# Projections regrouped in pairs, and their moves out of PSUM shared by part number

## The edit

It gives the fills other slots. Slot C loses all but V0 and RK: V4, V5, QK0 and QK4 leave it. Slots A and B get two projections each, except for slot B of q = 1, which keeps one value projection and XT. Turn q = 0 goes from five projections to four and q = 3 from four to five. And a QK or V part is moved out by VectorE if its number is odd and by ScalarE if it is even, where before VectorE moved what stood in A and B and ScalarE what stood in C. Per unit VectorE goes from eleven such moves to eight and ScalarE from five to eight.

```diff
     due = {
-        0: {"A": [("V", 1)], "B": [("V", 2), ("V", 3)], "C": [("V", 4), ("V", 5)]},
-        1: {"A": [("V", 6)], "B": [("V", 7)]},
+        0: {"A": [("V", 1), ("V", 2)], "B": [("V", 3), ("V", 4)]},
+        1: {"A": [("V", 5), ("V", 6)], "B": [("V", 7)]},
         2: {}, 3: {},
     }[q]
     ahead = {
         0: {},
-        1: {"B": [("XT", 0)], "C": [("QK", 0)]},
-        2: {"A": [("QK", 1)], "B": [("QK", 2), ("QK", 3)], "C": [("QK", 4)]},
-        3: {"A": [("QK", 5)], "B": [("QK", 6), ("QK", 7)], "C": [("V", 0)]},
+        1: {"B": [("XT", 0)]},
+        2: {"A": [("QK", 0), ("QK", 1)], "B": [("QK", 2), ("QK", 3)]},
+        3: {"A": [("QK", 4), ("QK", 5)], "B": [("QK", 6), ("QK", 7)], "C": [("V", 0)]},
     }[q]
 def on_vector(when, part):
 
-    return part % 2 == 1 if when is None else when in "AB"
+    return part % 2 == 1
```

## What the kernel has to compute

```python
def attention(xn, ctx):                       # cross attention
    qh = heads(xn @ Wq.T) * 64 ** -0.5
    kh, vh = heads(ctx @ Wk.T), heads(ctx @ Wv.T)
    p = softmax(einsum('bqhd,bkhd->bhqk', qh, kh))
    return einsum('bhqk,bkhd->bqhd', p, vh).reshape(b, q, 1024) @ Wo.T + bo

x = x + tanh(g_xattn) * attention(layernorm(x), ctx)
logits = layernorm(x) @ router_w.T            # 8 experts, top 2 per token
g = sigmoid(top2(logits)); g = g / (sum(g) + 1e-10)
x = x + tanh(g_ffn) * sum_e g_e * ((silu(xt @ w_gate[e]) * (xt @ w_up[e])) @ w_down[e])
```

## The kernel as it stood

| | |
|---|---|
| time, median of 3 | 672.86 us |
| the profiled execution | 673.06 us, span 671.3 us |
| TensorE matmul busy | 613.8 us (91%) |
| VectorE busy | 509.3 us (76%) |
| ScalarE busy | 398.2 us (59%) |
| GpSimd busy | 283.0 us (42%) |
| 250 to 300 us of the span | TensorE 48.20, VectorE 40.98, ScalarE 32.24 us busy of 50 |

### One profiled run, no edit

The page is one execution under the profiler, slowest core; times in us unless marked ns, Lnnn a source line. Parts: engine busy times, 40 slices in busy tenths (PEclk is TensorE's granted clock), DMA queues, the critical chain, the costliest instruction groups (busy, mean ns, idle before and its releaser), DMA issues.

```text
span 671.3 us, 17379 instructions
## 1 busy us (share of the span) xinstructions
PE 613.8 (91%) x4803; PEld 534.9 (80%) x4804; DVE 509.3 (76%) x1479; ACT 398.2 (59%) x1553; POOL 283.0 (42%) x565
## 2 busy tenths in 40 slices
PE   3799999999999999999999999999996989989981
PEld 3688888888978888888988888888985878778861
DVE  4787878788878787887878787887887565666656
ACT  2467666676665766666765667666764556555540
POOL 4661324334242535243342525343232664556752
PEclk9999999999999999999999999999998999999996
DMA  8400000000010000000000102000002232253396
GB/s 231 134 18 1 17 9 25 11 25 16 16 32 0 32 8 24 8 24 8 24 26 6 32 0 63 8 8 8 10 25 58 73 84 68 79 134 92 86 263 198
DMA packets 48472, 33.25 MB, mean 50 GB/s; under 512 B 5416, under 2 KB 45488, under 8 KB 48432
## 3 DMA queue, kind: packets, MB, share of 16 engines
q1 hardware_dynamic: 39152, 21.10, 11.8%
q0 software_dynamic: 4608, 9.51, 4.2%
q10 hardware_dynamic: 4672, 2.17, 1.2%
HBM read 19.03 MB, written 13.73 MB: 49 GB/s over the span
## 4 chain that ended last, share of the span: by engine, by line
PE 47%; DVE 24%; issue 14%; POOL 7%; DMA 3%; ACT 2%; DVEq 1%; SPq 1%; POOLq 1%; ACTq 0%
PE ob L957 8%; PE pj L861 6%; PE pj L863 4%; PE pj L862 4%; PE pj L1058 4%; PE sa L934 4%; DVE p_buf L1273 3%; DVE neg_maxb L1265 3%; POOL sorted_rows L604 2%; DVE qkT L1188 2%; DVE x_all L1214 2%; PE ta L945 1%; DVE xcT_lo L1191 1%; POOL rs L519 1%; DVE v L1188 1%
## 5 line engine op out<-in xcount | busy, mean ns | idle before, releaser
L604 POOL DMA_INDIRECT sorted_rows<-rows,slot x64 | 65.6, 1025 | 169.3 <-DVE rows L1158 150.4
L714 ACT ACTIVATE p_buf<-sa,neg_maxa 128x128 f32<-128x128 f32 x256 | 90.5, 366 | 77.2 <-DVE neg_maxa L1265 74.8
L656 POOL DMA_INDIRECT results<-y,places x80 | 77.8, 973 | 52.0 <-issue 28.2
L714 ACT ACTIVATE p_buf<-sb,neg_maxb 128x128 f32<-128x128 f32 x256 | 92.7, 404 | 0.0
L934 PEld LDWEIGHTS sa<-qkT 64*128 64x128 f32 x512 | 62.5, 189 | 17.0 <-issue 11.2
L934 PE MATMUL sa<-qkT 64*128 64x128 f32 x512 | 74.9, 287 | 0.8 <-DVE qkT L1188 0.8
L934 PE MATMUL sb<-qkT 64*128 64x128 f32 x512 | 74.9, 287 | 0.0
L1188 DVE COPY v<-pj 128x512 f32<-128x512 f32 x80 | 54.5, 687 | 20.8 <-PE pj L863 20.2
L861 PE MATMUL pj<-wvo_hi,xcT_lo 128*128 128x512 f32 x128 | 61.3, 479 | 8.9 <-DVE v L1188 5.7
L957 PE MATMUL ob<-v,pT_buf 128*128 128x128 f32 x512 | 64.6, 280 | 3.0 <-ACT pT_buf L722 2.9
L957 PEld LDWEIGHTS ob<-v,pT_buf 128*128 128x128 f32 x512 | 60.7, 194 | 5.1 <-issue 3.8
(11 more groups left out here) (204 smaller groups left out, 1767.6 us busy)
## 6 DMA issues: line engine op xcount, KB each, us to landing
xt<-sorted_rows SPq DMA_DIRECT2D x80, 65.0 KB, 1.9
qkT<-results SPq DMA_DIRECT2D x16, 256.0 KB, 4.0
x_in<-in_x SPq DMA_DIRECT2D x16, 128.0 KB, 2.1
c_in<-in_ctx SPq DMA_DIRECT2D x16, 128.0 KB, 2.5
out<-qkT ACTq DMA_DIRECT2D x8, 256.0 KB, 2.6
results<-y,places POOLq DMA_INDIRECT x80, 2.3
sorted_rows<-pad_rows SPq DMA_DIRECT2D x2, 520.0 KB, 5.5
sorted_rows<-pad_rows SPq DMA_DIRECT2D x16, 65.0 KB
```

Source lines behind the costliest of these rows:

```text
L604: nc.gpsimd.indirect_dma_start(sorted_rows[n], bass.IndirectOffsetOnAxis(slot[:, us, b, k:k + 1], axis=0), rows[:, us * UB + b, k, :], Non ...
L656: nc.gpsimd.indirect_dma_start(results, bass.IndirectOffsetOnAxis(places[:, r:r + 1], axis=0), y[:, r, :], None)\
L714: op = nc.scalar.activation(p_buf[:, c, par, i * P:(i + 1) * P], s_ps[c][:, i * P:(i + 1) * P], ACT.Exp, bias=neg_max[c][:, i:i + 1], scal ...
```

## Forecast, written ahead of the run

TensorE was taken as the bound (busy 48 to 49 of every 50 us in attention), with ScalarE now holding three turns. Turns of 7.8, 7.9, 7.5 and 8.3 make 31.5 against 30.6 us; 0.9 times 16 adds about 14: 686 us, range 666 to 700.

## Timing with the edit

Slower: a run takes 3.5% more time than it did.

The changed kernel takes 697.29 us (median of four, 696.21 to 699.47) against 674.43 us before (median of four, 672.77 to 676.22): a ratio of 1.035, interval 1.032 to 1.039, some 23 us slower. Further on, the ratios of the other kernels are to the kernel before as it was measured beside them, 672.9 to 673.8 us.

What follows compares the result with a forecast made beforehand.

Steps and rivals of the forecast that it cites:

- Direction and stage: Whole kernel: slower, chance 0.75, about 14 us more from the attention stage, with start and tail unchanged.
- the projections behind the weighing had hidden the exponentials: Attention turns before the change: projections fill TensorE's time until the exponentials are through, hiding a loop of 6 to 6.8 us.
- a turn with five projections would be held by TensorE: Fourth turn of each unit: it now has five projections, and TensorE holds it at 8.3 us.
- the size of the turns: Four turns of a unit: about 7.8, 7.9 and 7.5 us held by ScalarE, 8.3 by TensorE; 31.5 against 30.6.
- 3.4 us until sa's exponentials start: Turns of V1, V2 and of V5, V6: the first exponentials begin about 3.4 us after the scores, behind ScalarE's copy.
- 3.8 for ScalarE's round: Each turn: ScalarE needs 3.8 us from the first exponential on sa to the end of the last on sb.
- 0.5 for one more copy: Turns of V1, V2 and of V5, V6: a further ScalarE copy adds 0.5 us to the exponentials' time.
- The sum itself: Whole kernel: 0.9 us per unit times 16 units is about 14 us more, given as 686 us.
- ScalarE's own loop: Attention turns: scores wait for both exponentials of the turn before; 6 to 6.8 us, hidden behind TensorE before the change.
- TensorE's waits for a free bank would go: Attention stage: TensorE's bank waits, about 0.5 us each, vanish but turn into waits for exponentials.
- ScalarE's copies as the culprit: Attention turns: ScalarE now copies ahead of sa's and again ahead of sb's exponentials, making three turns 7.8, 7.9 and 7.5 us.
- Relieves an engine that is not the bound: Per unit, three copies of sixteen move from VectorE (687 ns) to ScalarE (586 ns); VectorE is not the bound.

## Afterwards

### Why the prediction missed the size

**Direction and stage: right.** Slower was forecast, by 13 us to 686 us, from the attention stage alone. The kernel lost 23 us, 697.3 against 674.4, all of it there: the last scores of the stage start 24.6 us later and what follows is 1.5 us shorter.

**The main cause: right in kind, and shown for 18 of the 23 us.** The prediction said that the projections behind the weighing had hidden the exponentials, and that a turn with five projections would be held by TensorE. The change took V5 and QK4 out of the slot behind the weighing and put them ahead of the turning in later turns. (It also took out V4 and QK0; with V4 instead of V5 back, and QK4, the kernel took 688.4 us, and QK0 was put back in no run.) With both back there, and ScalarE moving what stands in that slot as before, but all other pairs and the rest of the new sharing kept, the kernel took 679.2 us. That is 18 us less than the changed kernel. QK4's place is 9 of them (697.0 to 687.8 us with V5 already back): in the last turn of the changed kernel TensorE waits only 0.20 us, for the rows of X2T, and the turn grew from 7.67 to 8.45 us, while behind the weighing of the third turn the same projection cost 0.26 us. The other 9 come only when V5 is back and ScalarE, not VectorE, moves it (687.8 to 679.2 us). V5 back with VectorE moving it gave nothing (697.0 us); it also left V6 alone in its slot, and these two effects were not taken apart.

**The failed step: the size of the turns.** The prediction set the four turns at 7.8, 7.9, 7.5 and 8.3 us, 31.5 in all. In the changed kernel they measure 7.94, 8.27, 7.47 and 8.45, 32.13 in all. The missing 0.63 us, times 16 units, are 10 us, nearly all of the 11 by which 686 was short. The terms given for the first two turns, 3.4 us until sa's exponentials start, 3.8 for ScalarE's round and 0.5 for one more copy, add up to only 7.7 us, less than the 7.8 and 7.9 it gave; the 0.24 us from the end of the last exponential to the next scores has no term of its own. (The sum itself, 672.9 and 14, gives 687 and not 686.)

More than half of the missing time is the second turn. The prediction gave its exponentials the same start as the first turn's, 3.4 us after the scores. They start 3.3 us after them in the first turn and 3.7 in the second. The chain that ended last shows why:

```profile
294.18 1.52 ACT p_buf L714 x8
295.73 0.19 DVE rdenb L1271
...
296.55 0.61 DVE rows L1123 x2
297.16 0.14 issue
297.30 0.30 PE pj L896
297.60 0.23 PE pj L861
```

The late exponentials on sb hold VectorE's last normalization, the normalized rows stand behind it in VectorE's list, and X2T, the small product that transposes those rows, stands at the head of TensorE's slot A. The scores began at 295.84 and took 1.1 us, so X2T waited 0.3 to 0.4 us and both projections behind it with it; then V6's copy and the exponentials came late as well. With V4 and QK4 back behind the weighing X2T waited no more, and the second turn fell from 8.27 to 7.89 us, the 7.9 of the prediction. The prediction had only ScalarE's own loop and left out the way from late exponentials over VectorE to the next turn. The Trainium skill, "PSUM — Partial Sum Buffer", section "Engine vs sequencer instructions", says that the queues of ScalarE and VectorE are strict FIFO and that matmuls keep program order. The trace agrees: with V5 and QK4 back and VectorE's copy of V5 ahead of the rows, X2T waited 0.65 us for them; with that copy on ScalarE, next to nothing.

The first turn was 0.14 us longer than forecast, and there the step that failed is that TensorE's waits for a free bank would go. Those for a bank with queries or keys did (4.1 us between 60 and 480 us of the span before, none after); V3's wait for V1's move by VectorE stayed (5.7 us before, 5.5 after). It now holds up V4, whose copy stands inside ScalarE's round:

```profile
292.01 0.50 PE L861 MATMUL pj<-wvo_hi,xcT_lo 128*128 128x512 f32 x1 [0.72 <-DVE v L1188]
```

```profile
293.70 0.59 ACT L703 COPY v<-pj 128x512 f32<-128x512 f32 x1 [0.29 <-PE pj L863]
```

From the start of sa's exponentials to the end of sb's ScalarE took 4.7 us in this turn, where the prediction had 3.8 and 0.5.

**ScalarE's copies as the culprit: only partly right.** The prediction laid the loss on copies standing ahead of the exponentials. With the new slots and VectorE moving all of slots A and B the kernel took 699.6 us, no less. With the old slots and only the sharing by part number it took 682.9 us, 9 us more than before. The trace of that kernel lays its longer second turn (7.78 us, 7.42 before) on VectorE, not on ScalarE: the copy of V5, now VectorE's, stands ahead of the normalized rows, and X2T waits 0.2 to 0.3 us for them, which it did not before; the old slots with only that copy back on ScalarE were not run. On the new slots the sharing costs nothing more: with VectorE's list long, the rows are late (second turn 8.82 us), with ScalarE's list long, the exponentials are (8.27 us).

**"Relieves an engine that is not the bound": right.** VectorE lost 30 us of work, and the kernel became no faster by it. The third turn, forecast at 7.5 us and held by ScalarE, measured 7.47, and its scores wait for the exponentials; the fourth, forecast at 8.3 us and held by TensorE, measured 8.45.

**What stays open.** 6 of the 23 us are left at 679.2 us. The middle units hold some 2.7 of them (30.83 us, 30.66 before), mainly in the third turn, which has QK0 beside its four projections of before and is 0.22 us longer; the second, without QK0, is only 0.09 us shorter. The second projection of the pairs and V6's copy ahead of the exponentials lie on the chain that ended last there, but no run weighs them one by one. Nor is the second turn divided cleanly between the wait of X2T and the depth of its pair: with V4 and QK4 back behind the weighing X2T no longer waited and the turn was 0.38 us shorter, but the kernel's 688.4 us is no more than QK4's own 9 us below 697.3, and sa's exponentials still started 3.3 us after the scores, 2.0 before the change.

### What to carry to other kernels

A place in an in-order list is worth what the engine would have waited there. Before moving independent work, find the places where the bound engine waits for others (here behind the weighing) and leave the work in them; moved to a turn that is full, it costs its length. And follow a delay on one engine through the next in-order list to what stands at the head of the next turn, rather than closing the loop on the first engine. With VectorE moving all of slot B, the first and third turns became some 0.5 us shorter and the second and fourth as much longer, since the rows at their head were late for other reasons: GpSimd's inverse root in the second, VectorE's longer list in the fourth. The kernel took 696.1 us.

### What the runs showed that was not expected

With two PSUM banks used by turns, the place behind a pair of projections was the worse of the two tried for a small third product: X2T waited 1.18 us for the first one's bank, the second turn rose from 8.27 to 9.11 us and the kernel to 716.5 us. At the head of the same slot it waited 0.3 to 0.5 us in that turn, for the normalized rows.

Halving the gap between the shares of two engines brought nothing: VectorE at 69% and ScalarE at 60% of the span are slower together than 76% and 59%, with TensorE's clock granted in full in both (1.00 in every stretch of 50 us from 50 to 500 us).
